# A transformer kernel of four layers: new order of steps, new rule for TensorE's dummy products

### What is the reference?

```python
x = x + L0_xattn(layernorm(x), ctx, mask1)          # 16 heads of 8
x = x + L0_ffn(layernorm(x), ...)                   # router, top 2 of 8 experts, 128 -> 512 -> 128, gelu
x = x + L1_xattn(ctx, layernorm(x), bq, bk, bv, bo) # staircase mask: key j seen if j // 4 <= i
x = x + L1_ffn(layernorm(x), ...)                   # gelu(x w1) * (x v1), 352 wide, top 2
x = x + L2_xattn(layernorm(x), ctx, mask_keys, mask2)
x = x + L2_ffn(layernorm(x), ...)                   # silu gate, 256 wide, sparsemixer top 2
x = x + L3_xattn(layernorm(x), ctx, ctx, ...)
x = x + L3_ffn(layernorm(x), ...)                   # conv, self-attention, layernorm,
                                                    # softmax over 8 experts of 512 (relu), layernorm
def xattn(xq, xk):                                  # the core of each attention
    dots = einsum('bhid,bhjd->bhij', q, k) * 8 ** -0.5
    return einsum('bhij,bhjd->bhid', softmax(where(mask, dots, -inf)), v)
```

### What was edited?

It does five things. The lag and the arrival of a step's end are now one number for each pair of engines (`ARRIVES[from][to]`) where there was one for each end, and the arrival of a bank's last reader at PE goes the same way. The table `LEAD` has other entries throughout (two lines of each are shown), and `PATIENCE` is smaller. Some loads have longer lags in the model. A pause must be over 0.36 us (0.42 before) to get dummies, and their number leaves 0.14 us free (0.2 before). And dummies go into a pause only if, in the model, one of nine windows of length SIGHT placed around the pause's start holds less than the share NEED of work of PE.

```diff
--- before.py
+++ after.py
@@ -71,10 +71,11 @@
 SWITCH = 0.106
 BEGIN = 0.75
 SETTLE, RATE = 1.0, 205.0
-PATIENCE = 0.000434
+PATIENCE = 0.000311
 MODES = {"scores": "rows", "scores_t": "rows", "sums": "columns"}
 
-PAUSE, SPARE, FILL_US = 0.42, 0.2, 0.216
+PAUSE, SPARE, FILL_US = 0.36, 0.14, 0.216
+SIGHT, NEED = 3.41, 0.68
 
 
 
@@ -167,24 +168,32 @@
 }
 ENGINE = {kind: e for e, kinds in ON.items() for kind in kinds.split()}
 
-LAG = {"pe": 0.163, "act": 0.104, "dve": 0.081, "pool": 0.045, "sp": 2.0}
-ARRIVES = {"pe": 0.055, "act": 0.038, "dve": 0.037, "pool": 0.065, "sp": 0.05}
+LAG = {"pe": 0.163, "act": 0.0, "dve": 0.0, "pool": 0.0, "sp": 2.0}
+ARRIVES = {
+    "pe": {"pe": 0.0, "act": 0.145, "dve": 0.13, "pool": 0.034, "sp": 0.1},
+    "act": {"pe": 0.07, "act": 0.127, "dve": 0.126, "pool": 0.13, "sp": 0.1},
+    "dve": {"pe": 0.07, "act": 0.202, "dve": 0.127, "pool": 0.101, "sp": 0.1},
+    "pool": {"pe": 0.0, "act": 0.13, "dve": 0.127, "pool": 0.07, "sp": 0.1},
+    "sp": {"pe": 0.05, "act": 0.05, "dve": 0.05, "pool": 0.05, "sp": 0.05},
+}
 
 LEAD = {
-        ("act_load", "wk0"): 429.0, "added": 209.0, "down": -109.0, ("down", 0, 0): 68.0, ("down", 0, 1): 68.0, ("down", 1, 1): -282.0,
-        ("down", 2, 1): -282.0, "exps": -17.0, ("exps", 0, 0): 173.0, ("exps", 2, 0): -788.0, "first_k_rest": -580.0, "forward_kept": -59.0,
...
-        ("weigh", 1, 0): 58.0, ("weigh", 1, 1): 120.0,
+        "act": 572.0, "act_load": -127.0, ("act_load", "wv0"): -550.0, "added": 303.0, "divide": -57.0, ("divide", 1, 0): 1028.0, ("divide", 2, 0): 125.0,
+        "down": -142.0, ("down", 0, 1): 135.0, ("down", 1, 0): -198.0, ("down", 1, 1): -459.0, "expert": 61.0, "exps": -340.0, ("exps", 0, 1): -2.0,
...
+        "weigh": -41.0, ("weigh", 1, 0): 70.0, ("weigh", 1, 1): 465.0,
 }
 
 
@@ -234,7 +243,7 @@
                     stack.extend(open_)
                     continue
                 stack.pop()
-                far = max((way[y] + (self.lag[x] + ARRIVES[ENGINE[y[0]]] if x not in self.behind[y] and (ENGINE[y[0]] != "pe" or ENGINE[x[0]] != "pe") else 0.0)
+                far = max((way[y] + (self.lag[x] + ARRIVES[ENGINE[x[0]]][ENGINE[y[0]]] if x not in self.behind[y] and (ENGINE[y[0]] != "pe" or ENGINE[x[0]] != "pe") else 0.0)
                            for y in then[x]), default=0.0)
                 way[x] = far + self.us[x] + self.rank[x] + (SETTLE + self.kb[x] / RATE if self.kb[x] else 0.0)
             return way[step]
@@ -255,14 +264,14 @@
             best = None
             for step in ready:
                 e = ENGINE[step[0]]
-                begin = max([free[e]] + [ended[x] if x in self.behind[step] or e == "pe" and ENGINE[x[0]] == "pe" else known[x] + ARRIVES[e]
+                begin = max([free[e]] + [ended[x] if x in self.behind[step] or e == "pe" and ENGINE[x[0]] == "pe" else known[x] + ARRIVES[ENGINE[x[0]]][e]
                                          for x in self.after[step]])
                 n = sum(k for _, k in self.takes[step])
                 if n:
                     when = self.room(self.takes[step], bank_free, held)[0]
                     if when is None:
                         continue
-                    begin = max(begin, when + ARRIVES["pe"])
+                    begin = max(begin, when)
                 want = way[step] + LEAD.get((step[0], *step[1:3]), LEAD.get(step[0], 0.0))
                 keen = begin - PATIENCE * want + (SWITCH if e == "pe" and tiled != MODES.get(step[0]) else 0.0)
                 if best is None or (keen, -want) < best[:2]:
@@ -291,7 +300,7 @@
                 if len(left_by[tenant]) == emptiers[tenant]:
                     for b in places[tenant]:
                         del held[b]
-                        bank_free[b], emptied_by[b] = max(known[x] for x in left_by[tenant]), left_by[tenant]
+                        bank_free[b], emptied_by[b] = max(known[x] + ARRIVES[ENGINE[x[0]]]["pe"] for x in left_by[tenant]), left_by[tenant]
             for y in then[step]:
                 left[y] -= 1
                 if not left[y]:
@@ -311,6 +320,11 @@
             for tenant, _ in self.takes[step]:
                 for b in places[tenant]:
                     stays[b].append((begun[step], max(ended[x] + self.lag[x] for x in left[tenant]), left[tenant]))
+        works = [(begun[x], ended[x]) for x in order["pe"]]
+
+        def work(x, y):
+            return sum(max(0.0, min(z, y) - max(w, x)) for w, z in works)
+
         pe, last = [], None
         for step in order["pe"]:
             if last is None:
@@ -319,7 +333,7 @@
                 continue
             pause = begun[step] - last
             n = int((pause - SPARE) / FILL_US)
-            if pause > PAUSE and n:
+            if pause > PAUSE and n and any(work(last - SIGHT * k / 8, last - SIGHT * k / 8 + SIGHT) < NEED * SIGHT for k in range(9)):
                 for b in range(BANKS):
                     past = [x for x in stays[b] if x[0] < begun[step]]
                     if all(x[1] <= last for x in past):
@@ -328,6 +342,7 @@
                         emptied[name] = [x for stay in past[-1:] for x in stay[2] if ENGINE[x[0]] != "pe"]
                         self.many[name] = n
                         begun[name], ended[name] = last, last + n * FILL_US
+                        works.append((begun[name], ended[name]))
                         pe.append(name)
                         break
             pe.append(step)
@@ -347,11 +362,11 @@
 
 
     last = None
-    for name, lag, kb in (("ctx", 1.2, 256.0), ("x", 1.2, 128.0), ("wq0", 1.3, 64.0), ("cols", 1.7, 50.0), ("mask0", 2.6, 1.0)):
+    for name, lag, kb in (("ctx", 1.6, 256.0), ("x", 1.2, 128.0), ("wq0", 1.3, 64.0), ("cols", 1.7, 50.0), ("mask0", 2.6, 1.0)):
         add(("load", name), us=0.47, lag=lag, kb=kb, behind=[last], rank=50.0)
         last = ("load", name)
     last = None
-    for name, lag in (("wk0", 1.3), ("wv0", 1.3)):
+    for name, lag in (("wk0", 1.6), ("wv0", 1.6)):
         add(("act_load", name), us=0.45, lag=lag, kb=64.0, behind=[last], rank=50.0)
         last = ("act_load", name)
     for name, step in LATER.items():
```

More of the change, by code:

```diff
@@ L168 @@
 ENGINE = {kind: e for e, kinds in ON.items() for kind in kinds.split()}
-LAG = {"pe": 0.163, "act": 0.104, "dve": 0.081, "pool": 0.045, "sp": 2.0}
-ARRIVES = {"pe": 0.055, "act": 0.038, "dve": 0.037, "pool": 0.065, "sp": 0.05}
-LEAD = {
-        ("act_load", "wk0"): 429.0, "added": 209.0, "down": -109.0, ("down", 0, 0): 68.0, ("down", 0, 1): 68.0, ("down", 1, 1): -282.0,
-        ("down", 2, 1): -282.0, "exps": -17.0, ("exps", 0, 0): 173.0, ("exps", 2, 0): -788.0, "first_k_rest": -580.0, "forward_kept": -59.0,
[L176 to L186, removed]
-        ("weigh", 1, 0): 58.0, ("weigh", 1, 1): 120.0,
@@ new lines @@
+LAG = {"pe": 0.163, "act": 0.0, "dve": 0.0, "pool": 0.0, "sp": 2.0}
[6 more added lines that the diff above has]
+}
+LEAD = {
+        "act": 572.0, "act_load": -127.0, ("act_load", "wv0"): -550.0, "added": 303.0, "divide": -57.0, ("divide", 1, 0): 1028.0, ("divide", 2, 0): 125.0,
+        "down": -142.0, ("down", 0, 1): 135.0, ("down", 1, 0): -198.0, ("down", 1, 1): -459.0, "expert": 61.0, "exps": -340.0, ("exps", 0, 1): -2.0,
+        ("exps", 2, 1): 80.0, "first_k_mid": 33.0, ("first_k_mid", 1): -155.0, "forward_turn": -35.0, ("forward_turn", 1, 0): -354.0, "gates_bias": -98.0,
+        "gates_kept": -58.0, ("gates_turn", 0, 1): -328.0, "h": 59.0, ("h", 1, 0): -215.0, ("h", 2, 1): -27.0, ("high", 0, 1): 1849.0, "k_low": -3423.0,
+        ("k_low", 1): -207.0, "k_mid": 107.0, ("k_mid", 2): -406.0, ("kept", 0, 0): 1784.0, ("kept", 3, 1): 1784.0, "keys": -1605.0, ("keys", 1): 47.0,
+        ("load", "ctx"): -386.0, ("load", "wa1"): 23.0, "maxima": -443.0, ("maxima", 0, 0): 826.0, ("maxima", 1, 0): -819.0, ("maxima", 1, 1): 826.0,
+        ("maxima", 2, 1): 0.0, "mid": 34.0, ("mid", 1, 1): -453.0, "numbers": -19.0, "own_back": 67.0, "placed_a": -118.0, "placed_v": -107.0,
+        ("placed_v", 3, 0): 1080.0, "project": 235.0, "query_rows": 18.0, "recip": -56.0, ("recip", 1, 0): 1098.0, ("recip", 2, 0): 50.0,
+        ("rows", 0, 0): 176.0, ("rows", 1, 1): -456.0, ("rows", 3, 0): -112.0, ("scale", "q", 1): -482.0, ("scale", "q", 2): -482.0, "scaled": -78.0,
+        ("scaled", 1): 80.0, "scores": 5.0, ("scores", 0, 1): 108.0, ("scores", 1, 1): 150.0, ("scores", 2, 0): -227.0, ("scores", 3, 0): 150.0,
+        ("scores", 3, 1): 150.0, ("scores", 4, 0): -613.0, "scores_t": 30.0, ("scores_t", 2, 0): -1251.0, ("second", 0, 0): 1106.0,
+        ("shift_rows", 1, 0): -29.0, ("shift_rows", 1, 1): 245.0, ("shift_rows", 2, 0): -29.0, ("shift_rows", 2, 1): 245.0, ("shifted", 0, 1): -9.0,
+        ("shifted", 2, 0): 4280.0, ("shifted", 2, 1): 4280.0, ("stats", "q", 3): -144.0, "summed": -385.0, ("summed", 1, 1): 141.0, ("summed", 2, 1): 141.0,
+        "sums": -419.0, ("sums", 0, 1): -1400.0, ("sums", 1, 1): -96.0, ("sums", 2, 0): -1400.0, ("sums", 3, 1): -96.0, "turn": 209.0, "up": -160.0,
```

(2 more changed lines are left out.)

### Where does the old version spend its time?

One profiled execution on the slowest core, in us unless ns is written; L12 is line 12 of the kernel. 1 busy time (PEld: TensorE's weight loads), 2 busy tenths in 40 slices (PEclk: granted clock), 3 DMA queues, 4 the chain that ended last, 5 costly groups with the idle time before them and its releaser, 6 DMA issues.

```text
span 278.6 us, 8466 instructions; the slowest of 8 cores (275.6 to 278.6 us)
## 1 busy us (share of the span) xinstructions
PE 257.8 (93%) x3202; PEld 196.7 (71%) x3215; DVE 186.1 (67%) x596; ACT 162.6 (58%) x345; POOL 64.6 (23%) x161
## 2 busy tenths in 40 slices
PE   7798999999999989999999999999979997988993
PEld 4545668999967548999975546999645663643893
DVE  2699986575199994566796793777997823753223
ACT  2848889666776678323367678334476781471562
POOL 9164122023002139131002012441021111020200
PEclk9999999999999999999999999999968999999999
DMA  4486656899659301000366000006500000000000
GB/s 92 103 223 202 145 169 196 240 205 225 223 120 273 81 2 40 2 4 0 113 201 200 4 2 2 0 4 184 195 0 2 2 4 4 0 2 0 2 0 9
DMA packets 11814, 24.21 MB, mean 87 GB/s; under 512 B 2768, under 2 KB 6496, under 8 KB 11488
## 3 DMA queue, kind: packets, MB, share of 16 engines
q1 hardware_dynamic: 11488, 23.55, 30.8%
q10 hardware_dynamic: 288, 0.13, 0.2%
HBM read 21.25 MB, written 2.42 MB: 85 GB/s over the span
## 4 chain that ended last, share of the span: by engine, by line
PE 63%; DVE 15%; issue 10%; ACT 5%; POOL 3%; DMA 2%; SPq 1%; POOLq 0%; DVEq 0%; ACTq 0%
PE PS L1639 17%; PE PS L1650 12%; PE PS L1587 9%; DVE NM L1230 8%; PE PS L1567 5%; PE PS L1547 4%; PE PS L1519 3%; PE PS L1564 3%; DMA M<-in_mask 2%; ACT PT L1036 1%; PE PS L1596 1%; PE PS L1486 1%; POOL RSTD L922 1%; PE PS L1609 1%; DVE SEEN L1227 1%
## 5 line engine op out<-in xcount | busy, mean ns | idle before, releaser
L1036 ACT ACTIVATE PT<-PS 128x1024 f32<-128x1024 f32 (+2 forms) x72 | 65.5, 944 | 12.5 <-PE PS L1567 8.2
L1230 DVE TENSOR_REDUCE NM<-PS 128x1 f32<-128x512 f32 (+1 forms) x96 | 55.5, 633 | 1.8 <-PE PS L1547 1.8
L1650 PE MATMUL PS<-W,H 128*128 128x128 f32 (+1 forms) x352 | 49.1, 280 | 0.4 <-ACT H L1060 0.3
L1639 PE MATMUL PS<-XNT,W 128*128 128x128 f32 (+1 forms) x384 | 49.1, 277 | 0.0
L1639 PEld LDWEIGHTS PS<-XNT,W 128*128 128x128 f32 (+1 forms) x384 | 45.4, 187 | 1.3 <-DVE X L1350 0.5
L1650 PEld LDWEIGHTS PS<-W,H 128*128 128x128 f32 (+1 forms) x352 | 43.5, 191 | 1.4 <-DVE H L1334 0.5
L1587 PE MATMUL PS<-PT,V 128*32 128x128 f32 (+3 forms) x1088 | 35.9, 275 | 0.7 <-ACT PT L1036 0.5
L1060 ACT ACTIVATE H<-PS,C 128x128 f32<-128x128 f32 x96 | 27.2, 372 | 13.9 <-PE PS L1639 9.5
L928 POOL CAST HQ<-NM 128x4 bf16<-128x4 f32 x36 | 7.8, 216 | 102.9 <-DVE NM L1230 52.0
L1587 PEld LDWEIGHTS PS<-PT,V 128*32 128x32 f32 x1088 | 27.8, 111 | 5.4 <-issue 1.5
L1065 ACT ACTIVATE HG<-PS 128x256 f32<-128x256 f32 x40 | 15.1, 382 | 28.1 <-PE PS L1639 26.1
(11 more groups left out here) (191 smaller groups left out, 324.6 us busy)
## 6 DMA issues: line engine op xcount, KB each, us to landing
W<-in_we SPq DMA_DIRECT2D x16, 512.0 KB, 4.9
W<-in_we SPq DMA_DIRECT2D x8, 544.0 KB, 6.1
W<-in_we SPq DMA_DIRECT2D x8, 384.0 KB, 4.5
k_rows<-KPARTS SPq DMA_DIRECT2D x6, 192.0 KB, 3.3
KOPS<-k_rows SPq DMA_DIRECT2D x6, 192.0 KB
WA<-in_wattn SPq DMA_DIRECT2D x4, 256.0 KB, 7.6
k_rows<-KPARTS SPq DMA_DIRECT2D x6, 128.0 KB, 5.0
KOPS<-k_rows SPq DMA_DIRECT2D x6, 128.0 KB
```

Source lines behind the costliest of these rows:

```text
L1036: act.activation(o, x, ACT.Exp, scale=SCALE).then_inc(*ends("exps"))
L1230: dve.tensor_reduce(m, x, AX.X, ALU.max).then_inc(*ends("maxima"))
L1639: ins = pe.matmul(o[0:z, tile(2 * i + j)], W[:, wslot(l, e), w:w + z], x, start=True, stop=True)
L1650: ins = pe.matmul(bank("y", l, t, e)[:, 0:P], H[0:z, v % 4, j, :], W[0:z, wslot(l, e), w:w + P], start=(c == 0), stop=(c == last_chunk(l)) ...
```

### How long did it take before?

| what | us |
|---|---|
| time, median of 3 runs | 282.78 (280.31 to 282.87) |
| the profiled execution's own time | 280.35 |
| its span, slowest core (core 4) | 278.6 |
| spans of the 8 cores | 275.6 to 278.6 |
| TensorE busy | 257.8 (93%) |
| VectorE busy | 186.1 (67%) |
| ScalarE busy | 162.6 (58%) |
| GpSimd busy | 64.6 (23%) |

### What happened to the run time?

The kernel now needs 1.3% less time.

| | before | after |
|---|---|---|
| time, median of 6 runs | 283.06 us | 279.51 us (277.51 to 280.50) |
| ratio after / before | | 0.9873, 95% interval 0.9827 to 0.9919 |
| span of the slowest core in the profile | 278.6 us | 274.7 us |
| cores at half clock behind 200 us in the profile | 7 of 8 | 0 of 8 |

The kernel is 1.3% faster. The chip ran the two kernels once more in a later session and gave 0.9943 (0.9897 to 0.9989), a smaller gain; what differed is told with the last experiment. Ratios leave out the executions in which the cores of one die ran visibly slower than the others; the medians in microseconds hold all executions, so that a ratio can differ a little from the quotient of two medians.

The account below looks back on a forecast made before the run. TensorE was taken to bound the kernel, busy 257.8 of 278.6 us. From 282.8 us, 2.5 for the clock, 0.5 for dummies and 0.5 for the order were subtracted, giving 279.3 us, within 275.5 to 284.0.

Parts of the forecast that it names:

- The clock: Half clock at 204 us on core 4, some 6.5 us long, costs about 3.0 us; 2.5 us counted as gain.
- A dummy or an order: At the 204 us dip, an order without the thin stretch or a dummy beside it gives most of 3.0 us back.
- The dummies that hold up a step: Dummies at 220 to 260 us stand in pauses; 0.5 us counted for those that held a real step up.
- The better fit of the order: Of the 10% issue and 20.8 us of idle TensorE, 0.5 us gained by a better fit of the lags.
- The other side: New order or a dropped dummy at 220 to 260 us opens a thin stretch: 285.8 us; slower by over 1%, 0.16.

Follow-up runs that it names:

- the last experiment: Old order with the new rule for dummies and seven transposed-score products repeated: 0.9983 of the kernel before; the changed kernel again, same session: 0.9943.

### Why was the prediction right?

The time came out at 279.5 us where 279.3 was forecast. The direction and the main mechanism were right; that the sum is met within 0.2 us is luck, as its three terms missed and made up for one another. The main cause is the new order of steps, together with the dummies that it makes room for: the new order with the old rule for dummies took 0.9896 (0.9843 to 0.9949) of the time before, the old order with the new rule 1.0013 (0.9957 to 1.0069), and the new order without the seven dummies behind 200 us 0.9989 (0.9922 to 1.0056).

**The clock, 2.5 us forecast.** The mechanism held: TensorE had a pause of 0.98 us behind 201 us in layer 3's first attention tile, fell to the 1.2 GHz level for up to 6.8 us on seven of eight cores, and no longer does in the profile after. With the seven dummies in and right behind that gap taken out of the new order, six of eight cores fell again and the kernel took 280.25 us, against 277.87 us in the same session for the new order with the old rule and six of the seven in place: 2.4 us, and 2.2 us in the slowest core (277.1 and 274.9, medians). The Trainium skill, "TensorE: Matmul & The Clock Gate", What's actually happening, says that the gate passes half of the pulses after idleness and all of them under activity; the granted clocks of 0.50 and 1.00 agree. What the rows show ahead of the fall is not an idle engine but a thin stretch: two microseconds with TensorE busy for 0.88 or 0.89, and no pause in it longer than 0.98 to 1.12 us.

Two sizes in this term were off. One dip was priced at 3.0 us, from the spans of a core with it and one without (278.6 and 275.6). Measured between the same two steps it costs 2.1 us (15.8 against 13.7 us); the other 0.9 us lay ahead of it. And the gain was read from one stretch, while a dip also came at 244 to 248 us on two cores. Keeping the clock in the one gap did not pay in the old order: with the gap of 201 us filled by a product computed three times over, all cores of the profile held their clock there, yet the kernel took 280.9 us against 281.03. In its four executions 10 of 32 cores still had a mean clock below 0.995, against 24 of 56 for the kernel before. Why no more came of it is open; no run has the old order with a clean clock on all cores.

**A dummy or an order.** The prediction left open which would do it. In this change it takes both: the gap was there with the new order too (1.12 us when left empty), and in the old order the routine could place nothing at its start, because by the host's model all 8 PSUM banks were held. The new order sends the second transposed-score step after the gap, and that leaves banks for five dummies. It is not the only way to keep the clock: in the old order the repeated product, written to its own banks, did so too.

**The dummies that hold up a step, 0.5 us forecast.** This step failed. The change was read as one that removes dummies; it places 93 where there were 77 behind the start. Core 7's busy time in them went from 25.9 to 30.0 us. The rule by itself moved nothing that was measured: the old order with it took 281.2 us where the kernel before took 281.0.

**The better fit of the order, 0.5 us forecast.** This term was mis-sized: it is about 1.5 us. Over all executions, the cores whose mean clock was 0.995 or more had a median span of 276.0 us with the kernel before, and of 274.5 (after), 274.3 (new order, old rule) and 274.2 us (without the seven dummies). A part of it is 1.7 us in layer 0's experts and layer 1's attention, where core 7 ran 3.02 us of dummies before and 0.77 after. It is not a gain everywhere: layer 3's first attention tile takes 14.3 us in the new order against 13.7 in the old with its clock held, and ScalarE waits 0.50 us there for the step that was held back. The term that was too small made up for the one that does not exist and for the price of the dip.

**The other side.** The prediction's way to a slower kernel was a new thin stretch. None shows in the four profiles with the new order, other than where the dummies were taken out. In the six executions of the changed kernel 12 of 48 cores still had a mean clock below 0.995 (down to 0.984), so some falls are left; where they lie was not seen. In a later session a lower clock of 0.81 in full stretches came on top, and the gain was 0.6% instead of 1.3%.

Two things more stay open. Whether the new rule helps or harms on the new order: the ratios with it and without it, 0.9873 (0.9827 to 0.9919) and 0.9896 (0.9843 to 0.9949), can't be told apart, and they come from different sessions. And the time exceeds the slowest span by 1.8 us for the kernel before, but by 2.9 us for the new order with the old rule, so that 4.3 us less in the slowest span (279.2 to 274.9, medians) is 3.2 us less in the time; no run here tells why.

### What carries over to other kernels?

When dummy work is to keep TensorE's clock up, look first at whether it has a PSUM bank to write to: a gap right behind the step that takes the last banks has no room for a dummy at its start. Moving that step behind the gap makes room, at a price to its reader, here a wait of 0.50 us. Price a clock dip between two fixed steps around it, not by the spans of two cores. In a kernel timed by the slowest of 8 cores, list every stretch where TensorE is thin, also those that held in the profile at hand, and judge by several cores and profiles. When a run misses its forecast, look at the rows just ahead of the odd window: what looks like a thin stretch of the order can be one stop in the middle of a step.

### What did the runs show of the hardware?

The same program falls on some cores and not on others: in one stretch 7 of 8 cores before, and 4 of 8 with the same gap and the new rule for dummies. A dip of 6.8 us at half clock cost 2.1 us, and not the 3.4 us that half of it would be; a likely reason is that other engines set the pace in part of it (on core 4 VectorE was busy 2.00 us of the 2.00 from 206 to 208 us), which no run here isolates.

TensorE can stop in the middle of a product for no wait that the profile shows: for 2.04, 1.66 and 1.57 us on three cores of the old order with repeated products, each time with a fall to half clock behind it; at the same matmul the kernel before stopped for 0.40 us on core 4 and kept its clock. What holds it up is not shown.

In one session the granted clock was 0.81 for up to 15 us on six of eight cores, in profiles of two kernels, and fell to it while TensorE was busy without a pause; in the sessions before no core did. The Trainium skill, "TensorE: Matmul & The Clock Gate", Seeing it yourself, tells of a peak-current limiter that takes a die to 13/16 (81.2%) once three of its cores run dense matmuls. The level of 0.81 agrees. That it takes a whole die did not hold here: in the profile of the changed kernel the stretch was 15.1 us on the four cores of one die, 4.9 us on two cores of the other, and absent on its last two; and in the earlier sessions the same dense stretches of the same kernel ran at 1.00 on all eight.
